# An AdaLN block of linear attention and feed-forward on one core: later modulation summed by VectorE inside the attention loop, first projection in plain float32, moments on POOL, last group norm moved

## Chip, core and metric

One core of a Trainium2 chip runs the whole program. The metric is the device time of one execution in microseconds, lower is better. Before the change three runs gave 2689.17, 2691.05 and 2691.80; the median is 2691.05.

## What is computed

Inputs: x of 2 batches x 4096 tokens x 512, a condition c of 2 x 512, six 512 x 512 projection matrices with a token-shift mix vector each, an output matrix, feed-forward matrices 512 x 2048 and 2048 x 512. All in float32. The reference, cut:

```python
mod = (_silu(L0_c) @ L0_wmod).reshape(L0_c.shape[0], 6, 1, -1)
sa, ca, ga, sb, cb, gb = (mod[:, 0], mod[:, 1], mod[:, 2], mod[:, 3], mod[:, 4], mod[:, 5])
ga = (2 * (ga >= 0) - 1) * jnp.maximum(jnp.abs(ga), 0.25)      # gb the same
h = _layernorm(x, axis=-1) * (1 + ca) + sa
x = x + ga * attention(h, ...)
h = _layernorm(x, axis=-1) * (1 + cb) + sb
x = x + gb * (relu(h @ W1 + b1) @ W2 + b2)

# attention(x): xx = prev - x; lin(mix, W) = (x + xx * mix) @ W.T
r, alpha, g = sigmoid(lin(x_r, W_r)), sigmoid(lin(x_a, W_a)), sigmoid(lin(x_g, W_g))
decay = exp(-softplus(lin(x_w, W_w)));  k = tanh(lin(x_k, W_k));  v = lin(x_v, W_v)
u = alpha * k * v
state = state * decay + u;  mixed = r * state        # along the tokens
mn = groupnorm(mixed, 16 groups of 32) * gn_w + gn_b
return mn * g @ W_out.T + b_out
```

The modulation has six groups of 512 columns of wmod: shift and scale of the attention (0, 1), attention gate (2), shift, scale and gate of the feed-forward part (3, 4, 5).

## The kernel before

The 8192 tokens are cut into 16 blocks of 512. All blocks go through the attention first (block 0 in `first_body`, blocks 1 to 14 in a hardware loop `body(i)`, block 15 in `last_body`), then through the feed-forward part (16 blocks of 16 chunks j of 128 hidden channels). The attention's output goes to DRAM and is read back. Every engine has its own list of instructions, written by hand, and the engines meet at semaphores; nothing reorders them. SP issues all DMAs from one queue, in order.

**Products in three passes.** A float32 matrix product is made from rounded halves: `split_product` (L63 to L65) multiplies hi x hi, hi x lo (or lo x hi) and lo x hi in the fast float32r type. Each operand therefore needs a rounding (hi) and a subtraction (lo). For weights `weight_hi` (ScalarE, L142) and `weight_lo` (VectorE, L148) do this once, 128 x 2048 at a time. For the inputs of the projections there are 24 pieces n per block (projection m = n // 4 in the order w, k, a, v, r, g; chunk c = n % 4 of the 512 channels): ScalarE scales the previous token (`scale_prev`, L650) into one of three float32 slots, VectorE adds the current token (`mix_piece`, L1010), ScalarE rounds into one of four `in_hi` slots (`hi_piece`, L658), VectorE subtracts (`lo_piece`, L1015), TensorE uses the piece in 12 matmuls. `hi_piece(n)` waits until TensorE has used piece n - 4: that ring ties ScalarE and VectorE to TensorE.

**Attention, one block.** Projections go to six PSUM banks in turn. ScalarE evaluates w, k, a, r, g (`out_of_psum`, L688). VectorE multiplies k by a (`use_a`, L1027) and by v, straight from PSUM (`use_v`, L1033), which frees the bank; runs the recurrence (`scan`, L1041) and keeps the last state; multiplies by r (`use_r`, L1052), turns 32 x 32 blocks (`turn`, L1060), and makes the group norm of block i with `group_sum`, `group_center`, `group_variance` late in block i and `group_scale`, `turn_back`, `gate_y`, `y_lo_chunk` in block i + 1. POOL takes the inverse root (`group_rstd`). TensorE multiplies by W_out (`output(i - 1)`) between projections r and g of block i.

**The next block's h.** In block i VectorE takes statistics of x of block i + 1 after pieces 4 to 6, and `layer_norm_moments` (six operations of 128 x 4) after piece 7. POOL takes rstd (L1397) and its product with the mean (L1400). ScalarE normalises after piece 12, VectorE turns 32 x 32 blocks (`turn_rows`, L1002), SP exchanges them among partitions with 16 DMAs of 64 KB (`exchange_rows`, L413; `turn` in the feed-forward part, L1553), and ScalarE applies scale and shift (`modulated`, L720 and L1631). VectorE's `set_current` copies which shift and scale that is.

**Modulation.** Groups 0 and 1 are made at the start with c transposed as weights. Groups 2 to 5 are made in block 0: `later_rows(n)` (L155) is four plain float32 matmuls with two weight columns and 512 moving columns, after projection m = n; ScalarE copies the row, and `turn_later` (L162) turns it into columns. VectorE makes the two gates from them, and SP stores them as rows in DRAM. The feed-forward gate's store stands in SP's list before the loads of `rows_sb` that the last block needs.

**Last attention block.** It also makes h of the first feed-forward block: `bias_first` (L1273) adds the bias row to x, `join_first` (L1279, L1283) adds the gated attention output of block 0, then come statistics, normalisation, turns, exchange, and `split_h`. In feed-forward block 0 each engine calls `alongside(j)` after chunk j: the rest of block 15's group norm, the splits of W1 and W2, and `output(15)` before chunk 7 (`OUTPUT_AT`).

**Feed-forward, one block.** TensorE: `up(j)`, then `down(j - 2)`; ScalarE relu (L1638); VectorE rounds (L1719); POOL subtracts (L1772). At the end VectorE adds the bias (L1724), multiplies by the gate (L1729) and adds to x (L1733), for each of four token tiles.

## Time and profile before

The profiled execution took 2687.76 us; its span on the core is 2685.7 us, and some 2 us lie around it. It is 3.3 us under the median of the runs.

| engine | busy us | share of the span |
|---|---|---|
| TensorE (matmul) | 2647.8 | 99% |
| VectorE | 1807.3 | 67% |
| ScalarE | 1119.4 | 42% |
| POOL | 688.5 | 26% |

How to read it: the shares are means over two parts with different limits. The attention part ends near 1264 us; in it VectorE is busy about nine tenths of the time, after it about half. TensorE is busy nearly always, so what it does not fill, and what it does besides the three-pass products, is a short list of places.

### The profile page before, as it was taken

Reading aid. Unit: us, or ns where it says so; the run is one execution under the profiler, and the core shown is the slowest. Engines: PE = TensorE matmul, PEld = TensorE weight load, DVE = VectorE, ACT = ScalarE, POOL = GpSimd, SP = SyncE. Lnnn points to the kernel's source line nnn. Section 1 sums busy time; section 2 is a strip of 40 time slices with the busy share of each in tenths; the row PEclk is TensorE's granted clock in tenths of the full one; section 3 lists DMA queues with packets and bytes.
Section 4 is the critical chain, followed back from the end, with each engine's and each line's share of the span. In section 5 each row is a group of like instructions: output and inputs, shape, how many; then the busy total and the mean of one; then the engine's idle time right before and its main releaser. Section 6 shows DMA issues by size and latency. Waiting matters only on the chain.

```text
span 2685.7 us, 35293 instructions
## 1 busy us (share of the span) xinstructions
PE 2647.8 (99%) x11608; PEld 2170.1 (81%) x11608; DVE 1807.3 (67%) x2968; ACT 1119.4 (42%) x1829; POOL 688.5 (26%) x506
## 2 busy tenths in 40 slices
PE   8999999999999999998999999999999999999998
PEld 4788888888888888877778888888888888888887
DVE  7999999999999999988644454444545354445541
ACT  6677677776677777765311111111111111111111
POOL 0221122222221122222422222222222222223221
PEclk9999999999999999999999999999999999999999
DMA  6111111111111111134221221112120212122110
GB/s 238 31 48 47 36 35 38 45 34 46 47 47 47 27 38 44 38 95 126 75 63 16 62 58 52 39 39 62 47 62 16 62 51 59 17 61 61 48 31 16
DMA packets 321231, 141.33 MB, mean 53 GB/s; under 512 B 268592, under 2 KB 268720, under 8 KB 321200
## 3 DMA queue, kind: packets, MB, share of 16 engines
q1 hardware_dynamic: 321200, 140.93, 19.1%
q8 instruction: 18, 0.29, 0.1%
q14 instruction: 13, 0.11, 0.0%
HBM read 74.82 MB, written 33.57 MB: 40 GB/s over the span
## 4 chain that ended last, share of the span: by engine, by line
PE 92%; DVE 4%; DMA 1%; ACT 1%; SPq 1%; issue 1%; POOL 0%; ACTq 0%; DVEq 0%
PE ps L63 30%; PE ps L65 30%; PE ps L64 30%; DVE w_lo L1015 1%; PE ps L155 1%; DVE mixed_in L1010 0%; DMA f_gate_rows<-gate_cols 0%; SPq L413 0%; SPq L1553 0%; DVE w_lo L148 0%; ACT w_hi L658 0%; DMA wmod_y<-in_wmod 0%; ACT w_hi L142 0%; DVE square_normed L1091 0%; DVE g_sig L1097 0%
## 5 line engine op out<-in xcount | busy, mean ns | idle before, releaser
L1772 POOL TENSOR_TENSOR hid_lo<-hid,hid_hi 128x512 fp32r<-128x512 f32 x256 | 377.6, 1475 | 973.2 <-DVE hid_hi L1719 973.2
L63 PE MATMUL ps<-w_hi 128*128 128x512 f32 x1536 | 600.0, 391 | 17.3 <-DVE x2t L1033 5.9
L1638 ACT ACTIVATE hid<-ps,b 128x512 f32<-128x512 f32 x256 | 176.1, 688 | 1036.9 <-PE ps L65 1036.7
L64 PE MATMUL ps<-w_lo,w_hi 128*128 128x512 f32 x1536 | 598.4, 390 | 0.0
L65 PE MATMUL ps<-w_hi,w_lo 128*128 128x512 f32 x1536 | 598.2, 389 | 0.0
L1719 DVE CAST hid_hi<-hid 128x512 fp32r<-128x512 f32 x256 | 109.2, 427 | 724.4 <-PE ps L65 599.6
L63 PE MATMUL ps<-w_hi,hid_hi 128*128 128x512 f32 x1024 | 399.2, 390 | 2.9 <-POOL hid_lo L1772 2.9
L63 PE MATMUL ps<-h_hi,w_hi 128*128 128x512 f32 x1024 | 398.9, 390 | 2.5 <-DVE h_lo L1263 1.3
L64 PE MATMUL ps<-w_lo,hid_hi 128*128 128x512 f32 x1024 | 398.9, 390 | 0.0
L65 PE MATMUL ps<-w_hi,hid_lo 128*128 128x512 f32 x1024 | 398.8, 389 | 0.0
L64 PE MATMUL ps<-h_lo,w_hi 128*128 128x512 f32 x1024 | 398.4, 389 | 0.0
L65 PE MATMUL ps<-h_hi,w_lo 128*128 128x512 f32 x1024 | 398.4, 389 | 0.0
L658 ACT ACTIVATE w_hi<-mixed_in 128x512 fp32r<-128x512 f32 x384 | 242.2, 631 | 286.9 <-PE ps L65 267.0
L63 PEld LDWEIGHTS ps<-w_hi 128*128 128x128 f32 x1536 | 288.8, 188 | 84.6 <-issue 8.3
L65 PEld LDWEIGHTS ps<-w_hi,w_lo 128*128 128x128 f32 x1536 | 288.7, 188 | 60.2
L64 PEld LDWEIGHTS ps<-w_lo,w_hi 128*128 128x128 f32 x1536 | 288.8, 188 | 59.5
L1015 DVE TENSOR_TENSOR w_lo<-mixed_in,w_hi 128x512 fp32r<-128x512 f32 x384 | 264.3, 688 | 69.9 <-ACT w_hi L658 69.3
L1010 DVE SCALAR_TENSOR_TENSOR mixed_in<-hT,unmix,mixed_in 128x512 f32<-128x512 f32 x384 | 283.0, 737 | 0.8 <-ACT mixed_in L650 0.7
L650 ACT ACTIVATE mixed_in<-hT,mix 128x512 f32<-128x512 f32 x384 | 273.7, 713 | 0.1
L1406 POOL TENSOR_TENSOR g_var<-g_sum,share 128x16 f32<-128x16 f32 x64 | 34.1, 533 | 895.0 <-DVE g_sum L1081 895.0
L63 PEld LDWEIGHTS ps<-h_hi,w_hi 128*128 128x128 f32 x1024 | 192.2, 188 | 44.3 <-DVE h_lo L1263 2.1
L63 PEld LDWEIGHTS ps<-w_hi,hid_hi 128*128 128x128 f32 x1024 | 192.5, 188 | 43.1 <-POOL hid_lo L1772 3.3
(116 smaller groups left out, 3345.3 us busy)
## 6 DMA issues: line engine op xcount, KB each, us to landing
x2t<-in_x SPq DMA_DIRECT2D x31, 1024.0 KB, 5.2
o<-o_stage SPq DMA_DIRECT2D x64, 256.0 KB, 2.0
x2t<-turned SPq DMA_DIRECT2D x240, 64.0 KB, 2.3
xn<-o SPq DMA_DIRECT2D x15, 1024.0 KB, 6.3
xn<-hT SPq DMA_DIRECT2D x240, 64.0 KB, 2.2
out<-x2t SPq DMA_DIRECT2D x15, 1024.0 KB, 8.0
w_raw<-in_W SPq DMA_DIRECT2D x8, 1024.0 KB, 5.9
wmod_y<-in_wmod SPq DMA_DIRECT2D x4, 512.0 KB, 5.8
```

What stands on the lines that cost most here:

```text
L63: pe.matmul(acc, a_hi, b_hi, start=first, stop=False)
L64: pe.matmul(acc, a_hi, b_lo, start=False, stop=False)
L65: return pe.matmul(acc, a_lo, b_hi, start=False, stop=last)
L155: last = pe.matmul(rows, silu[:, k, :], wmod_group[:, k, :], start=k == 0, stop=k == KC - 1)
L650: act.activation(mixed_in[:, n % F32_RING], hT[:, c, 0:TOK], ACT.Copy, scale=mix[:, n:n + 1]).then_inc(prev_scaled, 1)
L658: act.activation(in_hi[:, n % HI_RING], mixed_in[:, n % F32_RING], ACT.Copy)\
L1010: dve.scalar_tensor_tensor(made, hT[:, c, 1:1 + TOK], unmix[:, n:n + 1], made, ALU.mult, ALU.add).then_inc(mix_ready, 1)
L1015: dve.tensor_tensor(in_lo[:, n % HI_RING], mixed_in[:, n % F32_RING], in_hi[:, n % HI_RING].bitcast(F32), ALU.subtract)\
L1406: pool.tensor_tensor(g_var[:, c, :], g_sum[:, c, :], share[:], ALU.mult)\
L1638: act.activation(hid[:, j % 2], up_bank[j % 2], ACT.Relu, bias=b1[:, j:j + 1])\
L1719: dve.tensor_copy(hid_hi[:, j % 2], hid[:, j % 2]).then_inc(hid_hi_set, 1)
L1772: pool.tensor_tensor(hid_lo[:, j % 2], hid[:, j % 2], hid_hi[:, j % 2].bitcast(F32), ALU.subtract).then_inc(hid_lo_set, 1)
```

## The change

1. **Later modulation.** `later_rows`, `turn_later`, ScalarE's copies and their loads of wmod (4 x 1 MB) go. The host passes the four groups transposed (`wmod_t`, 16 parts of 128 rows x 512) and c as rows. ScalarE and VectorE make silu of c on all partitions. In the attention loop SP loads one part of 256 KB per block (two in blocks 13 and 14), and VectorE's `sum_part` multiplies it by silu and sums along the row, one operation for each batch, between a `mix_piece` and its `lo_piece`. The loops of VectorE and ScalarE are cut in two (blocks 1 to 12, then 13 and 14); between them VectorE makes the attention gate, and SP stores it in block 13. The feed-forward gate is made in feed-forward block 0, at chunk 11, and stored and loaded there.
2. **First projection.** Projection w of block 0 is 16 plain float32 matmuls of raw weights and unrounded mixed inputs. Its weights are split later in block 0, in quarters on VectorE. The other weights of block 0 are loaded and split earlier or in quarters.
3. **Moments on POOL.** Nine POOL operations of 128 x 4 replace VectorE's six; `set_current` too is on POOL. The state of four chunks is kept by one operation. The product with r goes to the gate's slot in place of u.
4. **Last attention block.** Statistics are split around `use_v`; `turn_rows` stands after piece 23 and the first scan; ScalarE normalises after piece 22. Group sums, centring and variance of block 15 move behind `split_h` and into feed-forward block 0. `output(15)` comes before chunk 9, and the splits of W1 and W2 are dealt out anew: the last quarter of W2 uses the slot of W_out and is split at chunk 12. Joining and normalising block 1 starts one chunk later (`DELAY`, 3 for 2).
5. **Tail.** In the last feed-forward block bias times gate is added to x at chunks 5 to 8, and each token tile ends with a product from PSUM and an addition. The last two hidden chunks are taken by token tile.

```diff
         def first_body():
-            for m in range(NP):
+            for k in range(KC):
+                project_first(k)
+            pe.wait_ge(h_ready, KC)
+            for m in range(1, NP):
                 for k in range(KC):
                     project(0, m, k)
-                if m == 0:
-                    pe.wait_ge(h_ready, KC)
-                if 1 <= m < NP - 1:
-                    turn_later(m - 1)
-                if m < NP - 2:
-                    later_rows(m)
+            pe.wait_ge(w_ready[0], KC)
+        def project_first(k):
+
+            pe.wait_ge(w0_in[k], 16)
+            pe.wait_ge(mix_ready, k + 1)
+            for o in range(KC):
+                last = pe.matmul(proj_bank(o), w_raw[:, 0, k, o * P:(o + 1) * P],
+                                 piece_tile(0, k), start=k == 0, stop=k == KC - 1)
+                if k == KC - 1 or o == KC - 1:
+                    last.then_inc(proj_step, 1)
...
+        def sum_part(i, n, b):
+
+            dve.wait_ge(blocks_turned, KC * i)
+            dve.wait_ge(part_in, 16 * (n + 1))
+            dve.wait_ge(silu_rows_set, 1)
+            dve.scalar_tensor_tensor(gates[:, b], part_tile[:], 1.0, rows_sb[:, b], ALU.mult, ALU.mult,
+                                     accum_out=later[:, b, bass.ds(n, 1)]).then_inc(part_summed, 1)
...
             for c in range(KC):
-                piece(i, 8 + c)
+                mix_piece(i, 9 + c)
+                if c >= KC - batches:
+                    sum_part(i, parts[-1], c - (KC - batches))
+                lo_piece(i, 8 + c)
                 turn_back(j, c)
...
-        def body(i):
+        def body(i, parts, last_part=False):
             load_x(i + 1)
+            for n in parts:
+                if not last_part or n + 1 < PARTS:
+                    load_part(n + 1)
             exchange_rows(i + 1)
...
         load_x(blocks, 0)
-        sp.wait_ge(gate_step, 2 * GATE_STEPS)
-        store_gate(2, 2)
-        sp.wait_ge(gates_out, 3 * 16 * batches)
+        sp.wait_ge(gates_out, 2 * 16 * batches)
         for q in range(2):
             sp.dma_start(rows_sb[:, q], gate_dram[q][:, 0:D].partition_broadcast(P))\
...
+        def down_last(i):
+            a, b = JC - 2, JC - 1
+            for s, j in ((0, a), (1, a), (0, b), (1, b), (2, a), (2, b), (3, a), (3, b)):
...
+        def last_sum(i, s):
+
+            dve.wait_ge(down_step, F2_STEPS * i + JC - 1 + s)
+            dve.wait_ge(bias_folded, SUB)
+            dve.tensor_tensor(xn[:, s, :], sums[s], gate[:, i // per_batch, :], ALU.mult)\
+               .then_inc(last_scaled, 1)
+            dve.wait_ge(last_scaled, s + 1)
+            part = xt[:, i % 2, s, :]
+            dve.tensor_tensor(part, part, xn[:, s, :], ALU.add).then_inc(out_ready, 1)
```

TensorE, start of block 0, before: the end of projection w, the first group of later modulation, the start of projection k.

```order
L63 MATMUL ps<-w_hi 128x512
L64 MATMUL ps<-w_lo,w_hi 128x512
L65 MATMUL ps<-w_hi,w_lo 128x512
L155 MATMUL ps<-g_sig,silu 2x512 x4
L63 MATMUL ps<-w_hi 128x512
```

TensorE, the same place now: the last transposes of x, projection w, the start of projection k.

```order
L610 MATMUL ps<-ident,x2t 128x128 x4
L159 MATMUL ps<-ident,rows_sb 128x2 x8
L610 MATMUL ps<-ident,x2t 128x128 x12
L601 MATMUL ps<-square_normed,w_raw 128x512 x16
L67 MATMUL ps<-w_hi 128x512
L68 MATMUL ps<-w_lo,w_hi 128x512
L69 MATMUL ps<-w_hi,w_lo 128x512
```

Sixteen matmuls stand where 48 stood, and projection k follows at once.

VectorE in the last attention block, before, from the last `join_first` (L1279, L1283) on: statistics, moments (L73 to L80), `set_current` (L977, L980), then the first `use_a` (L1027).

```order
L1279 TENSOR_TENSOR first<-first,rows_sb 128x512
L1283 TENSOR_TENSOR x2t<-x2t,first 128x512
L984 BN_STATS stats<-x2t 128x6 x4
L73 TENSOR_TENSOR scratch<-stats 128x4
L74 SCALAR_TENSOR_TENSOR scratch<-stats 128x4
L75 TENSOR_TENSOR less_mean<-stats 128x4
L77 SCALAR_TENSOR_TENSOR scratch<-scratch 128x4
L78 TENSOR_SCALAR less_mean<-less_mean 128x4
L80 SCALAR_TENSOR_TENSOR var_eps<-scratch 128x4
L977 TENSOR_SCALAR keep_now<-keep 128x1
L980 TENSOR_SCALAR current<-modulation 128x8
L1027 TENSOR_TENSOR x2t<-x2t,gates 128x512
```

VectorE at the same place now, from the last `join_first` (L1334, L1338) on; `use_a` is L1084, `use_v` L1090, mix and low part L1059 and L1064.

```order
L1334 TENSOR_TENSOR first<-first,rows_sb 128x512
L1338 TENSOR_TENSOR x2t<-x2t,first 128x512
L1084 TENSOR_TENSOR x2t<-x2t,gates 128x512
L1059 SCALAR_TENSOR_TENSOR mixed_in<-hT,unmix,mixed_in 128x512
L1064 TENSOR_TENSOR w_lo<-mixed_in,w_hi 128x512
L1034 BN_STATS stats<-x2t 128x6 x2
L1084 TENSOR_TENSOR x2t<-x2t,gates 128x512
L1090 TENSOR_TENSOR x2t<-x2t,ps 128x512
```

The first product with v stands behind two statistics instead of four and six moments.

VectorE now, from the last low part of the last attention block on: scan (L1098), `turn_rows` (L1051), scans, `use_r` (L1112), a weight split (L152), `turn` (L1119), then `split_h` (L1316, L1318).

```order
L1064 TENSOR_TENSOR w_lo<-mixed_in,w_hi 128x512
L1098 SCALAR_TENSOR_TENSOR x2t<-decay,state,x2t 128x512
L1051 STREAM_TRANSPOSE turned<-first 128x4x4x32 x4
L1098 SCALAR_TENSOR_TENSOR x2t<-decay,state,x2t 128x512 x3
L1112 TENSOR_TENSOR gates<-x2t,gates 128x512 x4
L152 TENSOR_TENSOR w_lo<-w_raw,w_hi 128x2048
L1119 STREAM_TRANSPOSE turned<-gates 128x512 x4
L1316 CAST h_hi<-hT 128x512
```

Before, `turn_rows` stood after pieces 20 and 21, ahead of every scan.

## Rows read from the trace of the kernel before

**Rows 1.** The page: the span, and busy time, share and instructions of each engine.

```profile
span 2685.7 us, 35293 instructions
...
PE 2647.8 (99%) x11608; PEld 2170.1 (81%) x11608; DVE 1807.3 (67%) x2968; ACT 1119.4 (42%) x1829; POOL 688.5 (26%) x506
```

**Rows 2.** Stages: length, busy us (instructions) PE PEld DVE ACT POOL, PEclk, DMA share, GB/s.

```profile
103.40:133.00 29.60, 24.52 (x106) 19.36 (x105) 28.46 (x60) 19.67 (x34) 17.04 (x14) 1.00 0.00 1
...
250.00:1200.00 950.00, 949.31 (x4189) 785.72 (x4187) 863.74 (x1439) 672.43 (x1153) 236.87 (x180) 1.00 0.17 44
...
1176.00:1241.86 65.86, 57.08 (x241) 46.09 (x240) 55.04 (x95) 42.81 (x70) 13.87 (x11) 0.95 0.27 90
1241.86:1310.00 68.14, 64.92 (x280) 51.82 (x279) 50.22 (x64) 31.06 (x42) 25.88 (x18) 1.00 0.43 130
1310.00:1370.00 60.00, 57.13 (x245) 46.88 (x244) 34.73 (x53) 13.69 (x18) 20.04 (x11) 0.97 0.22 58
```

**Rows 3.** Waits of PE: waiter, releaser, us in total, times, longest.

```profile
PE ps L63 <- ACT x2t L688: 4.9, 2, 2.6
...
PE ps L63 <- POOL hid_lo L1772: 2.9, 1, 2.9
```

**Rows 4.** PE in order of time, blocks 0 and 1: start, us, operation, [idle before].

```profile
20.44 0.47 PE L63 MATMUL ps<-w_hi 128*128 128x512 f32 x1 [3.05 <-DVE w_lo L1015]
...
32.72 3.60 PE L155 MATMUL ps<-g_sig,silu 128*2 128x512 f32 x8
36.25 0.50 PE L63 MATMUL ps<-w_hi 128*128 128x512 f32 x1
...
47.41 0.41 PE L162 MATMUL ps<-ident,later_row 2*128 2x2 f32 x4
...
132.75 0.50 PE L63 MATMUL ps<-w_hi 128*128 128x512 f32 x1 [2.21 <-ACT x2t L688]
```

**Rows 5.** DVE and PE in order of time, last attention block.

```profile
1187.61 1.29 DVE L1273 TENSOR_TENSOR x2t<-x2t,rows_sb 128x512 f32<-128x512 f32 x2 [4.53 <-DMA rows_sb<-o_bias_rows]
...
1230.43 0.80 PE L63 MATMUL ps<-w_hi 128*128 128x512 f32 x1 [5.89 <-DVE x2t L1033]
...
1234.37 0.39 PE L63 MATMUL ps<-w_hi 128*128 128x512 f32 x1
```

**Rows 6.** PE and DVE in order of time, the last instruction of each.

```profile
2676.53 0.39 PE L65 MATMUL ps<-w_hi,hid_lo 128*128 128x512 f32 x1
...
2682.53 0.69 DVE L1733 TENSOR_TENSOR x2t<-x2t,xn 128x512 f32<-128x512 f32 x1
```

**Rows 7.** DVE in order of time, blocks 0 and 1.

```profile
18.15 0.75 DVE L1010 SCALAR_TENSOR_TENSOR mixed_in<-hT,unmix,mixed_in 128x512 f32<-128x512 f32 x1 [0.68 <-ACT mixed_in L650]
...
95.31 0.68 DVE L1052 TENSOR_TENSOR x2t<-x2t,gates 128x512 f32<-128x512 f32 x1
...
101.18 0.68 DVE L1015 TENSOR_TENSOR w_lo<-mixed_in,w_hi 128x512 fp32r<-128x512 f32 x1
```

**Rows 8.** Groups of instructions: out<-in, shapes, count, busy us, mean ns, idle before.

```profile
L1010 DVE SCALAR_TENSOR_TENSOR mixed_in<-hT,unmix,mixed_in 128x512 f32<-128x512 f32 x384 | 283.0, 737 | 0.8 <-ACT mixed_in L650 0.7
...
L1041 DVE TENSOR_TENSOR_SCAN x2t<-decay,state,x2t 128x512 f32<-128x512 f32 x64 | 81.6, 1274 | 0.0
...
L142 ACT ACTIVATE w_hi<-w_raw 128x2048 fp32r<-128x2048 f32 x14 | 26.6, 1904 | 0.0
...
L1400 POOL TENSOR_TENSOR negated<-less_mean,rstd 128x4 f32<-128x4 f32 x17 | 4.8, 283 | 1.3
```

**Rows 9.** POOL in order of time, last attention block.

```profile
1222.52 1.58 POOL L1400 TENSOR_TENSOR negated<-less_mean,rstd 128x4 f32<-128x4 f32 x1
```

**Rows 10.** SP's queue and ACT in order of time, handover and feed-forward block 0.

```profile
1239.28 10.78 SPq L413 DMA_DIRECT2D first<-turned  x16
...
1251.81 1.52 ACT L720 ACTIVATE hT<-first,current 128x512 f32<-128x512 f32 x2 [3.52 <-DMA first<-turned]
...
1360.80 0.81 ACT L1631 ACTIVATE hT<-xn,f_current 128x512 f32<-128x512 f32 x1 [12.44 <-DMA xn<-hT]
```

More of the change, by code:

```diff
@@ L52 @@
 ACT_OUT = PIECES - KC
+LATER = ("attention gate", "scale", "shift", "gate")
+PARTS = len(LATER) * KC
+OUTPUT_AT = 9
+W2_SLOT = [KC, KC + 1, KC + 3, KC + 2]
 def wait(engine, semaphore, value):
@@ L149, in weight_lo @@
           .then_inc(ready, 1)
-def modulation_rows(pe, rows, wmod_group, silu, done):
-    for k in range(KC):
-        last = pe.matmul(rows, silu[:, k, :], wmod_group[:, k, :], start=k == 0, stop=k == KC - 1)
-    last.then_inc(done, 1)
 def modulation_columns(pe, columns, rows, ident, batches, done):
@@ L864, in scalar @@
         first_body()
-        with act.Fori(1, blocks - 1) as i:
-            body(i)
+        with act.Fori(1, TURN) as i:
+            body(i, part_of(i))
+        with act.Fori(TURN, blocks - 1) as i:
+            body(i, parts_of(i))
         def last_body(i):
@@ L970, in feed_forward_gate @@
         def feed_forward_gate():
[L971 to L980 removed]
+            dve.wait_ge(part_summed, batches * PARTS)
@@ L981, in set_current, with set_first_current @@
+            gate_of("gate", 2, GATE_STEPS)
+        def set_first_current():
+            dve.tensor_scalar(current[:], modulation[:, 0, 0], 1.0, None, ALU.mult)\
                .then_inc(current_set, 1)
@@ L1401, in layer_norm_rstd, with set_current, next_norm @@
                 .then_inc(ln_rstd, 1)
+        def set_current(b):
+            keep_b = keep[:, bass.ds(b, 1)]
+            source = modulation[:, 1, 0] if isinstance(b, int) and b == blocks \
+                else modulation[:, 0, b // per_batch]
+            pool.wait_ge(h_ready, KC * b)
+            pool.tensor_tensor(keep_now[:], keep_b, ones[:, 0, 0:1], ALU.mult).then_inc(current_set, 1)
+            pool.tensor_tensor(current[:], source, ones[:], ALU.mult).then_inc(current_set, 1)
+        def next_norm(b):
+            moments(b)
+            layer_norm_rstd(b)
+            set_current(b)
         def group_rstd(j, c):
@@ L1615, in body @@
                     down(i, j - 2)
-            down(i, JC - 2)
-            down(i, JC - 1)
+            if after:
+                down(i, JC - 2)
+                down(i, JC - 1)
+            else:
+                down_last(i)
         body(0, True)
@@ L1737, in body @@
                 hidden_hi(i, j)
+                if not after and JOIN_AT <= j < JOIN_AT + SUB:
+                    fold_bias(i, j - JOIN_AT)
                 if before and j < SUB:
                     scale_sum(i - 1, j)
-                later = 0 if before else LATER
+                later = 0 if before else DELAY
                 if not before:
@@ L1780, in body @@
                     alongside(j)
-                if after and j == LN_AT + (LATER if first else 0):
+                if after and j == LN_AT + (DELAY if first else 0):
                     layer_norm_rstd(i + 1)
```

562 lines of the change are left out of this document (312 added, 250 removed).

## The prediction

> **What bounds the kernel.** First the page: TensorE is busy 99% of a span of 2685.7 us [rows 1]. In the attention loop 4189 matmuls fill 949.3 of 950 us [rows 2], 0.2266 us each; the 11,520 matmuls of three-pass products (11,608 records less 88 of plain float32 and transposes) make 2610 us that no edit here touches. So I looked only at what is left: 75 us of other TensorE work, idle time and low clock. The list of waits and the stages [rows 2, 3] put it in four places.
> (a) The start. The first product begins at 20.44, after a wait for a rounded input [rows 4]. The four groups of later modulation cost 3.5 us each (32.72 to 36.25), 14.1 in all, and their turns 0.33 each, 1.3. Then block 1 stalls for 5.1 us in all (29.60 less 24.52 [rows 2]), ending at 132.75 [rows 4]. VectorE is 28.5 of 29.6 us busy there: it is the bound from about 100 to 133, and whoever only shortens TensorE's list arrives earlier at the same VectorE.
> (b) The last attention block: 65.86 less 57.08 us idle, 8.8 us [rows 2]. It begins on VectorE, which waits 4.53 us for the gate rows at 1187.61 [rows 5]; TensorE then waits 2.6 us for a k output and 5.89 for VectorE's product with v [rows 3, 5]. After that its next nine matmuls take 3.94 us (1230.43 to 1234.37) where 2.04 is usual: the granted clock has fallen to its lower level, 1.2 GHz, after the idle time, which costs 1.9.
> (c) The first feed-forward block: 3.2 us idle in its first part, 2.87 at its end [rows 2, 3]. The window with that wait has a granted clock of 0.97; I put 1.7 us on it, as after the 5.89 us wait.
> (d) The end: the last matmul ends at 2676.9, VectorE at 2683.2 [rows 6].
>
> **Step 1, the first block.** ScalarE's first scaled input lets VectorE finish the mixed input at 18.9 [rows 7]; the rounding and subtraction behind it go, so the product starts at 19.05, 1.4 us sooner. It is now 16 plain float32 matmuls. The nearest row has the same 512 columns and type but 2 weight columns instead of 128: 3.53 us for 4, 0.88 each, 14.1 for 16, where 48 three-pass matmuls took 12.3 with their waits (20.44 to 32.72). I take 14.1; below it 10.9, 48 times 0.2266, is the floor of a product that small, and above it 18, if loads of 128 columns don't hide. The second projection can begin at 33.25 instead of 36.25. If TensorE alone decided, block 0 and 1 would win 1.4 - 1.8 + 14.1 + 1.3 + 5.1 = 20.1 us.
> It does not decide. I laid out VectorE's and ScalarE's lists for block 0 with spacings between starts of 0.60 to 0.66 us (VectorE, 128x512: nine operations from 95.31 to 101.18 [rows 7]), 1.3 (scan), 0.52 to 0.61 on ScalarE and 1.8 for a weight split, just under its 1.9 [rows 8]. ScalarE has three whole splits (g, output, and w, now late) and the sigmoid of the rows ahead of piece 16, which it rounds at 62.5; VectorE takes its first product with v at 68.7, while the projection of v ends at 65.9. Projection r wants that bank at 67.3: a new stall of 2.7 us. VectorE then starts its product with r at 85.7 instead of 95.31, because its list lost the early split of w (moved to later quarters), the attention gate and the moments, and because its input ring opens sooner. From there its list is as before, so piece 0 of block 1 is ready 9.6 us sooner, and TensorE, which arrives at 90.3, waits again. Up to the operation that releases the wait at 132.75 VectorE also loses the other gate (1.4) and the moments with their two copies (1.1), and gains the product for silu (1.2) and one sum (0.65): 9.6 + 1.4 + 1.1 - 1.2 - 0.65 = 10.3 us. **I take -10.3**; the bounds are -20.1 and, with plain matmuls at 18 and two us more of stall, -5.
>
> **Step 2, the loop.** Per block VectorE gains two sums (four in blocks 13 and 14). The trace has no accumulating product; the same operation without the sum takes 737 ns and a scan 1274 [rows 8], so 0.65 to 1.3 each between starts; I take 0.65, as one pass over 512 elements. It loses six moments, two small copies and three of four state copies, 1.5 us by their spacings of 0.08 to 0.2. Net zero, and VectorE idles 86.3 of 950 us, 6.9 per block [rows 2]. Each sum stands between a mix and its low part, but the ring of four inputs is 2.72 us deep per slot. Loads of the next 256 KB part stand in SP's queue ahead of the row exchange and wait for the sums, which come before the row turns that the exchange needs anyway. POOL's nine tiny operations come between statistics at piece 7 and ScalarE's use at piece 12, some 13 us. **0**, bounds -0.7 (all idle there) and +5.
> At the handover to POOL a row counts: its product of 4 columns at 1222.52 took 1.58 us while VectorE worked through 128x512 operations, where the mean of its kind is 0.28 [rows 8, 9]. The Trainium skill (SBUF — State Buffer, Who interferes with whom) says that the port pair shared by the two is an exclusive lock, and that the one that comes second waits for the whole instruction. By that rule each of the nine may wait up to one VectorE operation.
>
> **Step 3, last attention block.** SP no longer waits for the feed-forward gate and its 2 KB stores before it loads the rows, so the 4.53 us wait goes, and with it VectorE's lateness. Statistics are split around the products with v. From the block's start S the v projection gives its first bank at S + 41.5; VectorE, 4.6 us earlier than before, uses it by S + 42.9, wanted at S + 44.9. **-10.7**: all 8.8 idle and the 1.9 of low clock; bounds -10.7 and 0, if rows or statistics are late again.
>
> **Step 4, handover to the feed-forward part.** Here the change costs. Let T be the end of projection r. Row turns now stand behind the last piece and a scan, and ScalarE's normalisation waits for POOL: turns end about T + 7.2, where they ended at T - 1.8. SP's sixteen exchanges take 10.78 us, and data is usable 12.5 us after they begin (1239.28 to 1251.81 [rows 10]): T + 19.7. Four turns and four splits of 1.05 bring the last part of h at T + 26.5, wanted at T + 23.8: 2.8 us stall (1.3 before). The load of W2 and the output stores queue behind the exchange on SP, ScalarE's third output copy waits for a store until T + 25.7, so the first relu is 3 us late: up(2) and down(0) wait 2.5 together. The wait for y goes. At the block's end turns come one chunk later plus a weight split (w2's last quarter, 2.2 us), 5.6 us later than now; ScalarE's inputs come 13 us after them (in the row at 1360.80 ScalarE has waited 12.44 for them [rows 10]): up of block 1 waits 2.6, and relus are no longer blocked (2.87 goes). I keep the 1.7 of clock. After: 2.8 + 2.5 + 2.6 + 1.7 = 9.6; before: 3.2 + 2.87 + 1.7 = 7.8. **+1.8**, bounds -5 and +6.
>
> **Step 5, the end.** VectorE's three operations per token tile, 12 in all, ran 6.3 us past the last matmul [rows 6]. Bias times gate is folded in earlier, so two are left, 1.35 per tile, and tiles 0 and 1 finish 3.4 and 2.7 us before the last matmul: VectorE ends 2.0 after it, -4.3. Down's tile order asks for the last hidden low part 1.4 us sooner: +0.6. **-3.7**, bounds -4.3 and -2.
>
> **Sum.** -10.3 + 0 - 10.7 + 1.8 - 3.7 = -22.9 us. Against the profiled execution (2687.76 with its span of 2685.7) that is 2664.9; the median of the runs is 3.3 above that execution, 2691.05, so I forecast 2668.
>
> **Rivals.**
> *TensorE decides block 0.* If VectorE's list is less dense than I laid it out, step 1 gives -20: 2658. For: the projections' inputs come from a ring that TensorE opens. Against: VectorE is 96% busy in [rows 2]'s second stage. 0.17.
> *POOL is blocked.* If VectorE's operations stretch each of the nine by some 0.45 us (the row at 1222.52 was stretched by 1.3 [rows 9]), the moments take 7 instead of 3 us. The loop hides that in its 13 us; in the last block it moves the turns by 4 us, and the clock falls after the longer stall, 1.9: 2674. By the lock of the Trainium skill (SBUF — State Buffer, Who interferes with whom) this would be the rule whenever VectorE is dense; the one row agrees. 0.13.
> *The last block stays late.* Rows or joined input come late by another queue, VectorE lags, and step 3 is lost: 2679. 0.10.
> *VectorE becomes the loop's bound: slower.* A sum that waits for its part, or that runs many times slower than a pass, holds up every low part behind it. It decides from 6.9 us more per block; each us beyond costs 14. To be slower overall (over 2696) it must reach 6.9 + 28.3 / 14 = 8.9 us per block, some 5 per sum. No row comes near. 0.05, of which 0.02 slower.
>
> **Numbers.** The forecast has 0.55. The range reaches from the first rival, 2657, to beyond the second, 2677, and leaves out the third and fourth, 0.15. What a measurement here can tell from no change is 0.2%, 5.4 us: faster 0.95, same 0.03, slower 0.02.
>
> **What would show it.** Right: plain matmuls in pairs of 0.44 us from 19.05; no waits over 0.5 us from 135 us to the last attention block; none of the 5.89 us kind; VectorE's last operation 2 us after the last matmul. The wait before r in block 0 (2.7 us), the one at block 1's start, and the one for h at the handover show where the rest went. Wrong: waits in the loop, plain matmuls over 1.1 us each, or a handover that loses over 15 us.

## The result and the profile after

The changed kernel took 2672.89 us (median; 2670.9 to 2673.75), the kernel before 2691.34 beside it: a ratio of 0.9932, 95% interval 0.9918 to 0.9946, or 18.5 us less. Faster was forecast, at 2668; it is 5 us short of that. The profiled execution took 2670.9 us, its span is 2668.6 (2685.7 before), so the traces differ by 17.1.

The page, the lines that answer to [rows 1]:

```profile
span 2668.6 us, 35461 instructions
...
PE 2635.5 (99%) x11544; PEld 2161.2 (81%) x11544; DVE 1795.5 (67%) x2853; ACT 1119.1 (42%) x1823; POOL 744.7 (28%) x685
```

The stages after, with the columns of [rows 2]:

```profile
92.00:122.06 30.06, 24.60 (x106) 18.90 (x104) 29.86 (x50) 21.08 (x37) 22.75 (x24) 1.00 0.02 8
250.00:1150.00 900.00, 899.22 (x3965) 742.89 (x3964) 818.66 (x1303) 641.41 (x1101) 252.67 (x298) 1.00 0.18 44
...
1223.45:1300.00 76.55, 68.91 (x295) 54.56 (x294) 53.48 (x70) 36.79 (x49) 32.14 (x26) 1.00 0.35 99
```

TensorE after, in order of time, all that begins the product or follows a longer wait, and at the end the second part of h:

```profile
19.08 13.97 PE L601 MATMUL ps<-square_normed,w_raw 128*128 128x512 f32 x32 [1.74 <-DVE square_normed L1059]
...
69.66 0.50 PE L67 MATMUL ps<-w_hi 128*128 128x512 f32 x1 [2.55 <-DVE x2t L1090]
...
100.80 0.50 PE L67 MATMUL ps<-w_hi 128*128 128x512 f32 x1 [2.39 <-DVE w_lo L1064]
...
109.36 0.50 PE L67 MATMUL ps<-w_hi 128*128 128x512 f32 x1 [1.46 <-ACT decay L716]
...
122.06 0.50 PE L67 MATMUL ps<-w_hi 128*128 128x512 f32 x1 [1.53 <-ACT x2t L716]
...
1037.82 0.50 PE L67 MATMUL ps<-w_hi 128*128 128x512 f32 x1 [0.78 <-ACT x2t L716]
...
1214.45 0.50 PE L67 MATMUL ps<-w_hi 128*128 128x512 f32 x1 [1.50 <-DVE x2t L1090]
...
1230.65 0.50 PE L67 MATMUL ps<-w_hi,y_hi 128*128 128x512 f32 x1 [1.61 <-ACT o_stage L781]
...
1250.63 0.47 PE L67 MATMUL ps<-h_hi,w_hi 128*128 128x512 f32 x1 [2.81 <-DVE h_lo L1318]
...
1258.19 0.50 PE L67 MATMUL ps<-h_hi,w_hi 128*128 128x512 f32 x1 [0.77 <-ACT hid L1747]
...
1263.17 0.50 PE L67 MATMUL ps<-w_hi,hid_hi 128*128 128x512 f32 x1 [1.95 <-DVE w_lo L152]
...
1356.14 0.50 PE L67 MATMUL ps<-h_hi,w_hi 128*128 128x512 f32 x1 [2.55 <-DVE h_lo L1817]
...
1357.20 0.50 PE L67 MATMUL ps<-h_hi,w_hi 128*128 128x512 f32 x1
```

Read beside [rows 4, 5]: the first product starts at 19.08 instead of 20.44; the wait that ended at 132.75 now ends at 122.06; the 4.53 us wait for the rows and the 5.89 us wait for the product with v are gone, and 1.50 us is left. What is new stands from 1230 on.

To see where time went I compare the same events in both traces: the first matmul of the output product in attention blocks 1, 14 and 15 (the last one; this is the T of the prediction, the end of projection r), the last matmul's end, and VectorE's end.

```
stretch                          before    after    difference   forecast
start to block 1's product       164.19   153.51      -10.68      -10.3
to block 14's product            990.07   991.92       +1.85        0
to block 15's product, T          87.60    78.02       -9.58      -10.7
T to the last matmul's end      1435.06  1440.66       +5.60       +1.8 and +0.6
from there to VectorE's end        6.30     1.99       -4.31       -4.3
```

The last rows answer to [rows 6]; first TensorE, then VectorE:

```profile
2663.72 0.39 PE L69 MATMUL ps<-w_hi,hid_lo 128*128 128x512 f32 x1
...
2665.41 0.69 DVE L1857 TENSOR_TENSOR x2t<-x2t,xn 128x512 f32<-128x512 f32 x1
```

So most of the 5.8 us by which the sum was too good lie behind T, and the next place to look is who held ScalarE there. POOL in order of time, the moments of the last normalisation (nine operations of 128x4, then power and product):

```profile
1217.90 0.20 POOL L1462 TENSOR_TENSOR less_mean<-less_mean,half 128x4 f32<-128x4 f32 x1
1218.06 1.91 POOL L1465 TENSOR_TENSOR scratch<-scratch 128x4 f32<-128x4 f32 x1
1219.92 1.91 POOL L1466 TENSOR_TENSOR scratch<-scratch,ln_eps 128x4 f32<-128x4 f32 x1
1221.91 2.39 POOL L1468 TENSOR_TENSOR var_eps<-scratch 128x4 f32<-128x4 f32 x1
1224.38 1.01 POOL L1472 TENSOR_TENSOR rstd<-var_eps,half 128x4 f32<-128x4 f32 x1
1225.47 0.20 POOL L1475 TENSOR_TENSOR negated<-less_mean,rstd 128x4 f32<-128x4 f32 x1
```

ScalarE and SP's queue, what follows from it:

```profile
1225.71 2.93 ACT L759 ACTIVATE first<-x2t,negated,rstd 128x512 f32<-128x512 f32 x4 [4.09 <-POOL negated L1475]
```

```profile
1233.49 11.70 SPq L431 DMA_DIRECT2D first<-turned  x16
```

Three operations of 128x4, like those that took 0.20 us just before, took 1.91, 1.91 and 2.39. From 1217.00, where the moments begin, to the product at 1225.47 the chain took 8.5 us. ScalarE waited 4.09 of them, with input 23 and two output copies queued behind.

### The profile page after: what moved, and what is told of

The parts are those of the page before. It is cut to its first block, busy times and chain, and to the rows that moved or that the text cites. A ratio compares the mean times of both kernels' runs of the same rounds, so it can differ in the third digit from the quotient of the medians.

```text
span 2668.6 us, 35461 instructions
## 1 busy us (share of the span) xinstructions
PE 2635.5 (99%) x11544; PEld 2161.2 (81%) x11544; DVE 1795.5 (67%) x2853; ACT 1119.1 (42%) x1823; POOL 744.7 (28%) x685
## 4 chain that ended last, share of the span: by engine, by line
PE 92%; DVE 4%; ACT 1%; issue 1%; DMA 1%; SPq 0%; POOL 0%; DVEq 0%; POOLq 0%; ACTq 0%
PE ps L67 30%; PE ps L69 30%; PE ps L68 30%; DVE mixed_in L1059 1%; PE ps L601 1%; DVE w_lo L1064 1%; DMA part_tile<-in_wmod_t 0%; SPq L1647 0%; PE ps L567 0%; DVE w_lo L152 0%; DMA o<-o_stage 0%; ACT w_hi L146 0%; DVE x2t L1098 0%; DVE turned L1135 0%; DVE w_lo L1079 0%
## 5 line engine op out<-in xcount | busy, mean ns | idle before, releaser
L67 PE MATMUL ps<-w_hi 128*128 128x512 f32 x1520 | 593.7, 391 | 10.5 <-DVE x2t L1090 4.3
L68 PE MATMUL ps<-w_lo,w_hi 128*128 128x512 f32 x1520 | 592.3, 390 | 0.0
L69 PE MATMUL ps<-w_hi,w_lo 128*128 128x512 f32 x1520 | 592.2, 390 | 0.0
L1064 DVE TENSOR_TENSOR w_lo<-mixed_in,w_hi 128x512 fp32r<-128x512 f32 x380 | 262.4, 691 | 77.2 <-ACT w_hi L681 76.6
L1059 DVE SCALAR_TENSOR_TENSOR mixed_in<-hT,unmix,mixed_in 128x512 f32<-128x512 f32 x380 | 280.2, 737 | 0.1
```

The costliest lines, as they stand in the source:

```text
L67: pe.matmul(acc, a_hi, b_hi, start=first, stop=False)
L68: pe.matmul(acc, a_hi, b_lo, start=False, stop=False)
L69: return pe.matmul(acc, a_lo, b_hi, start=False, stop=last)
L1059: dve.scalar_tensor_tensor(made, hT[:, c, 1:1 + TOK], unmix[:, n:n + 1], made, ALU.mult, ALU.add).then_inc(mix_ready, 1)
L1064: dve.tensor_tensor(in_lo[:, n % HI_RING], mixed_in[:, n % F32_RING], in_hi[:, n % HI_RING].bitcast(F32), ALU.subtract)\
```

## The experiments

All ratios are to the kernel before, run beside each on the same chip, with 95% intervals; times in us are that ratio on 2691. An interval is some 4 us wide on each side, so where two edited kernels are 2 or 3 us apart the verdict rests on the waits in their traces.

**b_tail**: the kernel before, the last part of the change alone.

```diff
             for s in range(SUB):
-                sum_out(i, s)
-                if not after:
-                    scale_sum(i, s)
+                if after:
+                    sum_out(i, s)
+                else:
+                    last_sum(i, s)
```

(with `fold_bias`, `last_sum` and `down_last` as in the change)

> The kernel before with the change's last part alone: bias times gate folded into the rows earlier, two operations per token tile at the end, and the last two down chunks in the new tile order. Theory (step 5 of the prediction, the tail is independent of all else): VectorE ends 2.0 us after the last matmul instead of 6.3, and one wait of 0.6 us for the last hidden low part appears, so 3.7 us less than before, 2687.4 us. Rival (the store of the last tile, not VectorE, sets the end, and the fold costs VectorE time in the block): 0 to -1 us.

Measured: 0.9989 (0.9980 to 0.9998), -3.0 us. TensorE's last matmul and VectorE's last operation:

```profile
2676.85 0.39 PE L65 MATMUL ps<-w_hi,hid_lo 128*128 128x512 f32 x1
```

```profile
2678.55 0.69 DVE L1770 TENSOR_TENSOR x2t<-x2t,xn 128x512 f32<-128x512 f32 x1
```

VectorE ends 2.0 after the last matmul, and the wait for the last hidden low part, 0.58 us, is there (2672.85). The step stands by itself: it doesn't need the rest of the change.

**b_rows**: the kernel before, the rows loaded ahead of the feed-forward gate.

```diff
-        sp.wait_ge(gate_step, 2 * GATE_STEPS)
-        store_gate(2, 2)
-        sp.wait_ge(gates_out, 3 * 16 * batches)
+        sp.wait_ge(gates_out, 2 * 16 * batches)
```

(and the three lines ahead of the load of f_gate)

> The kernel before with one edit: SP stores the feed-forward gate just before it loads it in the first feed-forward block, so that the loads of the rows for the last attention block do not wait for it. Theory (the 4.53 us wait of VectorE for the rows is what makes the last attention block late): the wait goes, the 5.89 us wait for the product with v falls to about 1.4, the 2.6 us wait for the k output and the low clock go, in all -9 us, about 2682. Rival (the order of statistics and products with v in the changed kernel did it): the waits only shrink, by -4.5 us or less.

Measured: 0.9995 (0.9986 to 1.0004), -1.3 us: no difference that this can tell. VectorE no longer waits for the rows and TensorE no longer for the k output, but:

```profile
1229.24 0.79 PE L63 MATMUL ps<-w_hi 128*128 128x512 f32 x1 [5.88 <-DVE x2t L1034]
```

The block takes 84.01 us instead of 87.60, 3.6 less. (Block 1's output came 2.1 later in this execution, 0.5 of it before the last of block 1's waits and 1.6 in slower matmuls behind it, which the edit does not touch.) My theory fell. Counted from block 14's product, VectorE makes the first product with v 3.3 us sooner than before (1228.51 less 1156.34, against 1229.70 less 1154.26), and TensorE wants it 3.3 us sooner too, since its wait for the k output is gone: the wait between the two is as long as ever. What is left as its cause is VectorE's own list: ahead of that product stand four statistics, six moments, two copies and three low parts of y. The next run asks for that.

**a_v_late**: the changed kernel with the statistics and the low parts of y ahead of the product again (the moments stay on POOL).

```diff
             piece(i, 15)
-            use_a(i, 0)
-            piece(i, 16)
             join_first(SUB - 1)
...
+            for s in range(SUB):
+                dve.wait_ge(first_step, 2 * s + 2)
+                layer_norm_stats(blocks, s)
+            for c in range(KC):
+                if c == KC - 1:
                     use_v(i, 0)
...
+                use_a(i, c)
+                if c == KC - 1:
                     use_v(i, 1)
...
+                piece(i, 16 + c)
+                if c < KC - 1:
+                    y_lo_chunk(j, c)
```

> The changed kernel with one thing undone: in the last attention block VectorE makes all four statistics ahead of its products with a and v, and three of the four low parts of y between the products with a, as the kernel before did. Moving the rows alone took only 2.65 us of waiting away and left the 5.88 us wait for the first product with v. Theory (that wait is made by VectorE's own list: 1.2 us of statistics, 1.8 of low parts and 1.1 of moments stood ahead of the product): the wait of 1.50 us becomes 4.5, with 1 to 2 us of low clock behind it, so the last attention block takes 4 to 5 us more; in return statistics end 5 us sooner and the waits for an output copy (1.86) and for h (2.81) behind it shrink or go; together between -1 and +2 us. Rival (the gate rows made VectorE late, and they now come in time): the wait stays at 1.5 us.

Measured: 0.9934 (0.9920 to 0.9947), against 0.9932 for the changed kernel: the same. Within it both sides moved:

```profile
1216.59 0.79 PE L67 MATMUL ps<-w_hi 128*128 128x512 f32 x1 [4.03 <-DVE x2t L1090]
...
1251.54 0.47 PE L67 MATMUL ps<-h_hi,w_hi 128*128 128x512 f32 x1 [0.84 <-DVE h_lo L1318]
```

```profile
1205.00:1245.00 40.00, 35.97 (x148) 29.14 (x147) 32.06 (x46) 19.36 (x29) 10.37 (x13) 0.91 0.21 47
```

The wait for v is 4.03 instead of 1.50, with a granted clock of 0.91 around it, and the block takes 83.02 us instead of 78.02. In return T to the last matmul takes 5.1 us less (1435.16 from start to start, 1440.27 in the changed kernel). The order of the statistics and low parts is worth 5 us in the last attention block and costs 5 in the handover. POOL's moments were stretched here too, one of them to 2.52 us:

```profile
1211.62 2.52 POOL L1455 TENSOR_TENSOR less_mean<-stats 128x4 f32<-128x4 f32 x1
```

**a_last_dve**: the last moments back on VectorE.

```diff
                 layer_norm_stats(blocks, q)
+            dve.wait_ge(ln_rstd, 2 * blocks)
+            dve.wait_ge(ln_stats, SUB * (blocks + 1))
+            moments_steps(dve, ln_step, MOMENT_STEPS + blocks - 1, stats, less_mean[:], var_eps[:],
+                          scratch, -0.5)
```

> The changed kernel, with the moments of the last normalisation (for the feed-forward part) made by VectorE's six steps again, POOL keeping only the power, the product and the copies. Theory (POOL's tiny operations were stretched from 0.2 to 1.9 to 2.4 us by VectorE, which held ScalarE for 4.09 us and so the row turns, the exchange, h and the output copies): ScalarE starts the normalisation at about 1222 instead of 1225.7, the exchange begins 4 us sooner, the waits of 1.61 us for an output copy and 2.81 us for h go, in all -4 to -6 us against the changed kernel, 2668. Rival (the turns stand behind VectorE's last piece and scan whatever POOL does): the exchange moves by under 1 us, and so does the time.

Measured: 0.9922 (0.9908 to 0.9936), 2.7 us under the changed kernel's ratio. POOL, ScalarE, SP's queue and TensorE:

```profile
1218.11 1.01 POOL L1476 TENSOR_TENSOR rstd<-var_eps,half 128x4 f32<-128x4 f32 x1 [38.66 <-DVE var_eps L84]
```

```profile
1222.33 2.92 ACT L759 ACTIVATE first<-x2t,negated,rstd 128x512 f32<-128x512 f32 x4
```

```profile
1230.10 11.90 SPq L431 DMA_DIRECT2D first<-turned  x16
```

```profile
1247.43 0.47 PE L67 MATMUL ps<-h_hi,w_hi 128*128 128x512 f32 x1 [1.81 <-DVE h_lo L1318]
```

ScalarE waits for POOL no more, the exchange begins 3.4 us sooner, the waits for output copies and for the first hidden tile are gone. The wait for h fell by 1.0 only, as TensorE now reaches it sooner. The wait of 1.95 for a weight's low part stayed. The direction of the theory holds, the size is below its range (-4 to -6); the two intervals overlap, and what carries the verdict is the waits that went.

**a_turn12**: row turns of feed-forward block 1 ahead of the last weight split.

```diff
-                if after and j == LN_AT + later + 2:
+                if after and j == LN_AT + (later + 1 if not before else 2):
                     turn_blocks(i + 1)
```

(gate at chunk 10, `part_lo(8, ...)` at chunk 13)

> The changed kernel with three steps of VectorE in the first feed-forward block moved: the turn of the rows for block 1 stands directly behind its normalisation at chunk 12 (was 13), the low part of W2's last quarter behind it at chunk 13 (was 12, ahead of the turn), the gate at chunk 10 (was 11). Theory (the 2.55 us wait for h at 1356.14 and the 1.06 us steps behind it are due to the turn that stands one chunk and a weight split too late): the sixteen exchanges begin 6 us sooner, the wait goes, -3 us. Rival (the exchange waits for the stores of the gate on SP, or the low part of h is bound by ScalarE's modulation behind relu 15): 0 to -1.

Measured: 0.9923 (0.9910 to 0.9937), 2.4 us under the changed kernel's ratio. The wait at 1356.14 is gone:

```profile
1355.89 0.39 PE L67 MATMUL ps<-h_hi,w_hi 128*128 128x512 f32 x1
```

So are the steps behind it: h's next part follows at 1356.57, 0.68 later, which is what three matmuls take; in the rows after it followed 1.06 later (1356.14 to 1357.20).

**b_quarter_later** and **a_split0_late** ask what bounds blocks 0 and 1.

```diff
-    for k in range(KC):
-        last = pe.matmul(rows, silu[:, k, :], wmod_group[:, k, :], start=k == 0, stop=k == KC - 1)
+    last = pe.matmul(rows, silu[:, 0, :], wmod_group[:, 0, :], start=True, stop=True)
```

> The kernel before with one of the four matmuls of each group of later modulation (three quarters of that product are left out): 10.6 us less work on TensorE in block 0, VectorE's list untouched. Theory (VectorE is the bound of blocks 0 and 1): TensorE arrives earlier at the same VectorE, the wait that ends at 132.75 grows, and the time falls by 1 to 4 us. Rival (TensorE's list decides): all of it, -10.6 us.

```diff
             split_hi(NP)
+            pieces(i, 16, 20)
             split_hi(0)
             sig_rows()
-            pieces(i, 16, 20)
```

> The changed kernel with ScalarE's rounding of the first projection's weights and the sigmoid of the rows moved behind the roundings of inputs 16 to 19 of block 0. Theory (of the three splits ahead of input 16 this one holds VectorE's first product with v, and TensorE 2.55 us before projection r, with 1.7 us of low clock behind it): the wait goes, TensorE reaches block 1 4 us sooner, but VectorE's list is as long as before, so the waits at 100.80, 109.36 and 122.06 grow again and the time falls by 0 to 2 us. Rival (TensorE's arrival decides): -4 us.

The first leaves three quarters of the later modulation's products out. Counted from the first product, the last wait of block 1 ends at 108.2 us instead of 112.3, 4.1 sooner for 10.6 us less work. It is as long as before (2.23, was 2.21), against what I expected; instead three waits of 0.53, 0.55 and 0.80 appeared, and the one for an input's low part in block 1 grew from 1.16:

```profile
106.21 0.50 PE L63 MATMUL ps<-w_hi 128*128 128x512 f32 x1 [2.41 <-DVE w_lo L1014]
```

Behind the last wait 1.6 us went in slower matmuls, as in b_rows, so block 1's output came only 2.7 us sooner (161.46, was 164.19). The times give 0.9979 (0.9970 to 0.9988), -5.6 us; the profiled execution lies 2.3 above their median. So some four of the 10.6 us came through, about the upper end of what the theory had (1 to 4), and all 10.6 is excluded: TensorE's list counts here, but less than VectorE's.

The second: the stall ahead of projection r fell from 2.55 to 1.47, and this 1.1 came through whole. From the first product to block 1's output it takes 133.30 us, against 134.43 and 134.41 in the two executions of the changed kernel. (In the times of the traces the output lies at 153.90, between 153.51 and 154.68, because the first product itself starts at 20.60, 19.08 and 20.27 in these executions.) What went is an idle time of VectorE, which in the changed kernel waits for ScalarE's rounding of input 16:

```profile
63.37 0.69 DVE L1064 TENSOR_TENSOR w_lo<-mixed_in,w_hi 128x512 fp32r<-128x512 f32 x1 [1.01 <-ACT w_hi L681]
```

Apart from it VectorE is busy almost without a gap from there to 122.06 (60.7 of the 62.06 us from 60.00 on). The ratio is 0.9932 (0.9918 to 0.9945) and can't tell 1.1 us from none. Together: an idle time taken from VectorE comes through whole, work taken from TensorE in part. VectorE is the bound there.

**a_sum4**, **a_sum8**: where does VectorE bound the loop?

```diff
+            for r in range(repeats):
+                count = batches * repeats * (i - 1) + repeats * b + r
+                dve.scalar_tensor_tensor(gates[:, b], part_tile[:], 1.0, rows_sb[:, b], ALU.mult,
+                                         ALU.mult, accum_out=later[:, b, bass.ds(n, 1)])\
+                   .then_inc(again, 1)
+                dve.wait_ge(again, count + 1)
```

> The changed kernel with each of the two sums of a block made four times over in the twelve blocks of the first loop, each repetition after the one before it: 6 operations more per block, some 0.8 us each with the wait for the one before, 4.8 us of VectorE. Theory (VectorE has 6.8 us of idle time per block in the loop, and TensorE meets no wait until it is used up): less than 2 us in all over the changed kernel, about 2674. Rival (what counts is the stretch around the sums, where the low parts of two inputs stand behind them, and not the idle time of a block): waits of 1 us and more in each block, +12 us and more.

> The same with each sum eight times: 14 operations more per block, some 11.2 us. Theory (beyond 6.8 us each us costs one in each of the twelve blocks): 12 times 4.4, +53 us, about 2725, slower than the kernel before. Rival (the local one): 12 times 9 and more, +110 us. If the sums were nearly free beside other work: under +20 us.

Measured: 1.0104 (1.0088 to 1.0119) and 1.0362 (1.0346 to 1.0377): 46 and 115 us above the changed kernel, 3.8 and 9.6 in each of twelve blocks, as the local rival had it and not the theory. VectorE in the first, two of the repetitions; then 122.06 to 1100 in the changed kernel and in both:

```profile
520.14 0.68 DVE L998 SCALAR_TENSOR_TENSOR gates<-part_tile,rows_sb 128x512 f32<-128x512 f32 x1
520.75 0.08 DVE L998 DVE_READ_ACCUMULATOR gates<-part_tile,rows_sb  x1
520.86 0.69 DVE L998 SCALAR_TENSOR_TENSOR gates<-part_tile,rows_sb 128x512 f32<-128x512 f32 x1
```

```profile
122.06:1100.00 977.94, 977.16 (x4306) 807.30 (x4307) 889.09 (x1411) 694.77 (x1193) 268.91 (x313) 1.00 0.19 46
```

```profile
122.06:1100.00 977.94, 948.25 (x4105) 773.39 (x4105) 898.21 (x1492) 668.31 (x1146) 257.33 (x304) 0.99 0.18 43
```

```profile
122.06:1100.00 977.94, 902.25 (x3807) 729.34 (x3808) 901.44 (x1573) 618.56 (x1061) 233.16 (x278) 0.96 0.16 40
```

A repetition takes 0.73 us, so 4.4 and 10.2 were added per block. From one block's output product to the next it takes 79.87 us (318.83 to 398.70) and 85.72 (334.62 to 420.34), against 76.22 in the changed kernel (229.72 to 305.94): 3.7 and 9.5 more. Of what was added, all but some 0.7 us is lost. Both kernels leave VectorE more than 75 us of idle time in these 978, and TensorE idles all the same, 29.7 and 75.7 us, and at a lower mean clock. The wait shows whose place it is:

```profile
525.64 0.50 PE L67 MATMUL ps<-w_hi 128*128 128x512 f32 x1 [1.91 <-ACT x2t L717]
```

What holds the k outputs shows in VectorE's and ScalarE's rows:

```profile
523.55 0.70 DVE L1157 STREAM_TRANSPOSE square_normed<-turned 128x512 f32<-128x512 f32 x1
```

```profile
524.29 0.82 ACT L770 ACTIVATE square_normed<-square_normed,gn_wb 128x512 f32<-128x512 f32 x1 [3.32 <-DVE square_normed L1157]
```

In ScalarE's list the group norm's scale and shift of chunk 2 (L770) stands ahead of the first k outputs. It needs the chunk turned back by VectorE (L1157), and that turn stands directly behind the first burst of sums and one low part. ScalarE waits 3.32 us for it, takes the k outputs out of PSUM from 525.01 on, and TensorE, which needs the banks, starts at 525.64. So the slack at this place is some 0.7 us; the idle time of the block lies elsewhere.

**a_best**, **a_best2**, **after_again**: the edits together.

```diff
+            use_v(i, 1)
+            piece(i, 19)
             for q in range(SUB):
...
                 dve.wait_ge(first_step, 2 * q + 2)
                 layer_norm_stats(blocks, q)
...
-            for c in range(KC - 1):
-                piece(i, 20 + c)
+            for c in range(KC):
                 y_lo_chunk(j, c)
...
             for q in range(SUB):
                 turn_rows(blocks, q)
+            for c in range(KC):
+                piece(i, 20 + c)
```

> All that the runs point to in one kernel: the two edits above (turn at chunk 12, rounding of the first weights behind input 19); the moments of the last normalisation on VectorE; in the last attention block all statistics behind the second product with v; normalisation and row turns ahead of inputs 20 to 23, which only projection g behind the output product needs; the low part of W2's first quarter ahead of the centering at chunk 0. Theory: the waits 1.50, 1.61 and 0.25, 2.81, 0.77, 1.95 and 2.55 us all go, 11.4 us, and 1 to 2 in block 0: 2660 us, 12 us below the changed kernel. Rival (what is taken from one wait comes back in the next, as in the first block): -5 us.

> The best kernel so far (2659.6 us) with two of its remaining waits attacked: ScalarE copies the first tile of block 14's output after input 22 and the second before the last two outputs of projection r and the rounding of W1's second quarter (these copies held TensorE for 1.23 and 0.23 us), and VectorE makes the low part of W1's second quarter behind that of the first, before h, instead of at chunk 2 (a wait of 1.32 us). Theory: both waits go, h is still in time, -2.8 us, 2657. Rival (the low part of h or the first hidden input becomes late by the 2.3 us weight split put ahead of it): 0 to +1.

> The changed kernel itself once more, unedited, beside the three others on one chip. It says how far two executions of it lie apart in the handover: the waits there (1.61 and 0.25, 2.81, 0.77, 1.95, 2.55 us) hang on transfers. Expected: the same waits within 0.5 us each, a span within 2 us of 2668.6, and 0.993 of the time of the kernel before.

Measured: a_best 2659.56 us, 0.9890 (0.9875 to 0.9905); a_best2 2656.14, 0.9870 (0.9855 to 0.9886); the changed kernel again 2673.36, 0.9933 (0.9920 to 0.9947). a_best2 is 17.2 us below the changed kernel beside it and beats both. Its stage behind T, where the rows after had 68.91 of 76.55 us busy, is nearly full:

```profile
1245.00:1300.00 55.00, 54.91 (x241) 44.84 (x241) 40.15 (x50) 26.19 (x34) 32.17 (x21) 1.00 0.36 120
```

One execution differs from another by more than I had expected. The changed kernel again had the same waits within 0.5 us, but:

```profile
1245.00:1300.00 55.00, 49.95 (x204) 40.08 (x203) 39.86 (x52) 28.34 (x36) 30.80 (x20) 0.94 0.37 119
...
1345.00:1400.00 55.00, 52.12 (x222) 42.03 (x221) 25.66 (x39) 9.14 (x13) 13.55 (x10) 0.97 0.33 87
```

In the first trace the clock stayed at 1.00 in both stretches. It fell in the second, T to the last matmul took 2.8 us more (1443.03 against 1440.27), and the span is 2672.3, 3.7 above the first. For 2 or 3 us in this place only ratios over several runs can be trusted.

## Why the prediction came out as it did

**Step 1 was right in its mechanism, and lucky in its start.** -10.7 for -10.3. The sixteen plain matmuls took 14.0 us (14.1 forecast), the stall ahead of projection r is 2.55 and 0.24 (2.7), and VectorE makes its first products with v and with r at 68.92 and 85.56 (68.7 and 85.7). From the first product to block 1's output the gain is 9.3 us in both executions of the changed kernel (134.43 and 134.41, was 143.75), where the forecast has 8.9. The other 1.4 is the start, at 19.08 (19.05 forecast): in the second execution it stands at 20.27, because TensorE waits 1.68 us for a load of the first modulation's weights, and in the ten traces of kernels with the change it lies between 19.08 and 20.78, against 20.03 to 20.56 in the four without. The two runs on blocks 0 and 1 show that VectorE's list is the bound there. (The 96% busy that the first rival reads in the "second stage" of [rows 2] stands in the first of its rows; the second has 91%.)

**Step 2 missed 1.85 us, and its rival was mis-set.** The sums cost what I took, 0.68 us with the next operation 0.61 behind and a read of the accumulator of 0.08. But I compared them with the idle time of a whole block. 1.10 of the loss lies in block 13, the first with four sums: 77.25 us from its predecessor's output product to its own (992.01 to 1069.26), 76.15 before, with the wait of 0.78 at 1037.82 in it. The other 0.74 is spread over the eleven blocks before it, some 0.07 each, without a wait over 0.2 us; its cause stays open. The loss is there in both traces of the changed kernel (991.92 and 991.72 us, 990.07 before). The fourth rival said that VectorE decides from 6.9 us more per block, and that the kernel is slower than before from 8.9. a_sum4 shows 3.8 us lost per block at 4.4 added, and a kernel 1% slower than before. The sentence that failed is "It decides from 6.9 us more per block".

**Step 3 had the size and not the cause.** -9.6 for -10.7. "The 4.53 us wait goes, and with it VectorE's lateness" is wrong: the rows alone bring 3.6, within the block, and leave the 5.88 us wait. The order ahead of the product with v brings 5.0; of the remaining 1.0 no run tells anything.

**Step 4 is where the forecast failed**, +5.0 for +1.8. Of my terms 2.8 (measured 2.81) and 2.6 (2.55) were right. The 2.5 was right in size (0.77 and 1.95) and only in part in cause: 0.77 is the late relu, but the 1.95 at 1263.17 is a wait for the low part of W2's first quarter, which stood behind two centrings in VectorE's list; a_best, which puts it ahead of them, has no such wait. Missing were 1.86 for two output copies that ScalarE made late, because POOL held its normalisation, and 2.2 for h's later parts, which arrive by 1.06 us instead of 0.68, three steps in each of two places. The 1.7 of low clock did not come in this execution (it did in the next). I had "turns end about T + 7.2": the exchange began at T + 10.0. That is the rival *POOL is blocked*, which had 0.13 and should have been the forecast: it gave the moments with power and product 7 us, they took 8.5. Taking it away (a_last_dve) brought 2.7 us by the ratios, and the waits that went are those it had made. Its 2674 is also nearer to the 2672.9 measured than my 2668 is, but in part by luck: it has nothing for the loop and 1.9 of low clock that the first trace does not show. My terms for after were 9.6 and for before 7.8; measured they are 12.1 and 8.0 (6.1 of waits, 1.9 of low clock), which leaves 0.9 of the 5.0 unassigned. I had not priced that step 3's order is paid for here: a_v_late shows 5 us won and 5 lost.

**Step 5 was right**: VectorE 4.31 sooner, the wait for the last hidden low part 0.6; alone on the kernel before it is 3.0 by the times.

In the traces the sum was 5.8 us too good (-22.9 for -17.1): 1.85 in the loop, 1.1 in the last attention block and 3.2 in the handover, less 0.4 at the start. By the times it is 5 us, as the medians lie 18.5 apart and the two traces 17.1.

## What to carry to other kernels

Ask of added work not how long its engine idles per block, but what stands behind it in the queue and which wait that ends: 4.4 us of sums beside 6.9 us of idle time still cost 3.8. When two consumers hang on one list (the product with v, the row turns), moving one forward moves the other back; here both fitted once work that nobody needed yet (inputs 20 to 23) was moved behind them. Remove a suspected wait alone before believing that it carries the stage: the largest wait in the list of VectorE was worth a third of what I gave it. And before reading 1 us out of two traces, count from a common event: the first product of the changed kernel starts 1.2 us apart in its two traces.

## What the runs showed of the hardware

POOL's 128x4 operations ran at 0.20 us or were stretched, one of them to 2.52, and what VectorE did at the time decides. VectorE in order of time in the changed kernel, beside the rows of POOL above:

```profile
1216.77 1.27 DVE L1090 TENSOR_TENSOR x2t<-x2t,ps 128x512 f32<-128x512 f32 x2
1217.96 0.75 DVE L1059 SCALAR_TENSOR_TENSOR mixed_in<-hT,unmix,mixed_in 128x512 f32<-128x512 f32 x1
1218.62 0.68 DVE L1064 TENSOR_TENSOR w_lo<-mixed_in,w_hi 128x512 fp32r<-128x512 f32 x1
1219.22 0.68 DVE L1161 TENSOR_TENSOR y_lo<-g_sig,y_hi 128x512 fp32r<-128x512 f32 x1
1219.83 0.74 DVE L1059 SCALAR_TENSOR_TENSOR mixed_in<-hT,unmix,mixed_in 128x512 f32<-128x512 f32 x1
```

While VectorE multiplied by a bank of PSUM (L1090, one input in SBUF), six POOL operations took 0.20 each (1217.00 to 1217.90). The next began at 1218.06 beside the operations with two inputs in SBUF and ended at 1219.97, when three of them were over; the two behind it likewise, to 1221.83 and 1224.30. In block 14 the same holds beside VectorE's turns, which have one input: three POOL operations from 1106.19 to 1106.50 took 0.20 each, and the first, at 1103.40 beside a mix and a low part, 1.24. The Trainium skill (SBUF — State Buffer, Who interferes with whom) says that a VectorE instruction with at most one input in SBUF, outside the modes that use both port pairs, does not contend with POOL, and that one with two inputs there contends with a POOL instruction that reads SBUF; the trace agrees. The prediction took from the same section of the Trainium skill that each POOL operation may wait up to one VectorE operation; here three of them waited through three or four in a row, and the measurement decides. That sets where such work can stand: beside the products with v it ran unstretched.
